# Two groups of sorted batches, with the neighbouring attention's slots laid beside the expert tiles

**Profiler page.** How to read it: one execution, slowest core, us unless ns; L and a number is a source line. 1 busy time by engine, 2 the same in 40 slices (tenths; PEclk the granted TensorE clock), 3 DMA queues, 4 the chain that set the end, 5 groups by cost and what they waited for, 6 DMA issues and landing times. The chain is left out here.

```text
span 2768.4 us, 59333 instructions
## 1 busy us (share of the span) xinstructions
PE 2373.1 (86%) x18207; PEld 1302.6 (47%) x18207; DVE 1801.2 (65%) x7878; ACT 1679.5 (61%) x2766; POOL 1758.0 (64%) x2114
## 2 busy tenths in 40 slices
PE   1589999999966957999999999958999999999497
PEld 1234444444436833454544545433444444444387
DVE  2668888888832217776767677637888888886122
ACT  1267877787753423655656565535777777777243
POOL 7478989889543444444545443266889898884344
PEclk9999999999988977999999999977999999999699
DMA  2234334243316846465655646223343433431385
GB/s 71 68 78 104 83 93 103 80 106 89 80 37 199 241 116 146 106 137 114 128 123 112 129 110 134 47 62 73 80 104 81 104 94 82 107 86 46 105 245 180
DMA packets 229165, 296.52 MB, mean 107 GB/s; under 512 B 25220, under 2 KB 193611, under 8 KB 219632
## 3 DMA queue, kind: packets, MB, share of 16 engines
q1 hardware_dynamic: 217024, 264.45, 40.3%
q0 software_dynamic: 11392, 27.36, 2.9%
q10 hardware_dynamic: 432, 0.92, 0.1%
HBM read 211.03 MB, written 83.97 MB: 107 GB/s over the span
## 5 line engine op out<-in xcount | busy, mean ns | idle before, releaser
L1420 DVE CUSTOM_DVE_ANT_0 masked<-ps_max,con 128x512 bf16<-128x512 f32 (+3 forms) x3072 | 1395.9, 487 | 470.2 <-PE ps_max L1152 447.7
L822 ACT ACTIVATE probs<-ps_scores 128x1024 f32<-128x1024 f32 x960 | 972.7, 1019 | 407.9 <-PE ps_scores L1137 233.7
L1152 PE MATMUL ps_max<-kstack,qstack 112*128 112x512 bf16 (+3 forms) x3072 | 782.3, 310 | 68.9 <-DVE mx L1420 61.4
L619 POOL TENSOR_SCALAR_AFFINE_SELECT probs<-probs 128x512 f32<-128x512 f32 x768 | 477.6, 637 | 443.7 <-ACT probs L822 442.2
L1134 PE MATMUL ps_scores<-qstack,kstack 113*128 113x512 bf16 (+3 forms) x3072 | 671.1, 300 | 66.5 <-ACT probs L822 45.3
L1174 PE MATMUL ps_pv<-probs,vones 128*18 128x512 f32 (+3 forms) x6144 | 527.9, 439 | 4.4 <-POOL probs L619 4.4
L1152 PEld LDWEIGHTS ps_max<-kstack,qstack 112*128 112x128 bf16 x3072 | 260.9, 100 | 546.9 <-DVE mx L1420 401.3
L1134 PEld LDWEIGHTS ps_scores<-qstack,kstack 113*128 113x128 bf16 x3072 | 279.1, 98 | 218.4 <-ACT probs L822 48.1
L1137 PE MATMUL ps_scores<-qrope,krope 128*128 128x512 bf16 (+3 forms) x1024 | 271.9, 300 | 0.0
L1420 DVE DVE_READ_ACCUMULATOR2_ANT mx<- 128x1 f32 x3072 | 252.1, 82 | 0.0
L1174 PEld LDWEIGHTS ps_pv<-probs,vones 128*18 128x18 f32 x6144 | 123.1, 96 | 232.9 <-issue 199.9
(11 more groups left out here) (158 smaller groups left out, 3010.7 us busy)
## 6 DMA issues: line engine op xcount, KB each, us to landing
probs<-wexp_dram SPq DMA_DIRECT2D x70, 578.0 KB
kstack<-k_dram SPq DMA_DIRECT2D x576, 64.0 KB
q_dram<-qparts SPq DMA_DIRECT2D x48, 384.0 KB, 2.6
k_dram<-kparts SPq DMA_DIRECT2D x48, 384.0 KB, 2.5
qstack<-q_dram SPq DMA_DIRECT2D x96, 192.0 KB
tok<-sorted_dram SPq DMA_DIRECT2D x70, 257.0 KB, 3.1
qstack<-r_dram SPq DMA_DIRECT2D x64, 256.0 KB
kstack<-r_dram SPq DMA_DIRECT2D x64, 256.0 KB
```

The source lines that it names most:

```text
L619: last = pool.affine_select(out=v, in_=v, compare_op=ALU.is_ge, fill=0.0, base=0, pattern=[[0, 4], [1, P]], channel_multiplier=-1)
L822: act.activation(probs[quad % 2][:, piece, :], ps_scores[c % 2][:, :], ACT.Exp, scale=s["scale"])\
L1152: last = pe.matmul(ps[:, k * width:(k + 1) * width], qstack[par][0:s["krows"], h + k, i * P:(i + 1) * P], kstack[par][0:s["krows"], h + k, ...
L1420: last = dve.tensor_tensor_reduce(masked[n % 2][:, k * width:(k + 1) * width], ps_max[n % 2][:, k * width:(k + 1) * width], const("mask")[ ...
```

**Old kernel.**

| what | before |
|---|---|
| median of 3 runs | 2768.58 us (2768.31 to 2781.01) |
| the profiled execution | 2770.16 us, its span 2768.4 us |
| busy: TensorE / VectorE / ScalarE / GpSimd | 86% / 65% / 61% / 64% |
| mean granted TensorE clock | 0.952 |
| TensorE busy in 775:800, 800:825, 850:875 us | 23.43, 11.80, 21.86 of 25 us |
| TensorE busy in 1000:1025, 1050:1075, 1075:1100 us | 7.31, 17.93, 22.06 of 25 us |
| TensorE busy in 1775:1800, 1800:1825, 1875:1900, 1900:1925 us | 24.52, 21.89, 20.64, 22.46 of 25 us |
| granted clock in 1800:1825, 1875:1900, 1900:1925 us | 0.94, 0.57, 0.86 |
| TensorE busy in 2525:2550, 2550:2575, 2600:2625, 2625:2650 us | 23.70, 18.94, 10.69, 24.55 of 25 us |

**Reference program.**

```python
x = x + 0.5 * ffn(layernorm(x))
x = x + attn(layernorm(x))
x = x + 0.5 * ffn(layernorm(x))
# ffn: an attention and a mixture of experts, 16 heads of 8, causal
def ffn(x):
    x = x + mla_attention(rmsnorm(x, norm1_w), Wq, Wdkv, Wuk, Wuv, Wo, ln_g, ln_b)
    return x + moe(rmsnorm(x, norm2_w), gate_w, gate_b, W1, b1, W2, b2)
# moe: the one expert of 4 that argmax(x @ gate_w.T + gate_b) picks: 128 -> 512, relu, -> 128
# attn: 16 heads of 8 plus one rope key of 32 shared by the heads, causal, then W_o
```

**Change tried.** The 16 batches are sorted in two groups of 8, each with its own region, counters and plan, so the first group's 19 tiles can begin before the last batches are scattered; a stage has 38 tiles. Beside each tile every engine walks two slots of the drain of the attention before, from slot 8 after its last batch's scores; in e1, from tile 21 on, it walks three slots of a2's prologue beside each tile. A tile's results in PSUM move into the two score buffers, with one buffer for up and one shared by the turned rows and down (two each before). The third attention begins 80 slots before the second ends, in place of 40. Its zeroing of stale rows is spread over four places a batch. Core of the diff (of the expert loops only the new lines; ScalarE's changes in the same way):

```diff
-AHEAD = 2
+AHEAD = 4
...
-CAP = B * T + ROWS
+GROUPS = 2
+GROUP = B // GROUPS
+CAP = GROUP * T + ROWS
 CAP_TILES = CAP // ROWS
-TILES = B * T // ROWS + E - 1
-SORTED = E * CAP
+TILES = GROUP * T // ROWS + E - 1
+STAGE = GROUPS * TILES
+SORTED = GROUPS * E * CAP
+LOADED_AHEAD = 2
+DRAIN_FROM = 8
+DRAIN_SLOTS, AHEAD_SLOTS = 2, 3
+AHEAD_FROM = TILES + 2
+PLAN_STEP, PLAN_SLOT, TAILS_SLOT = B - 1, 4, 8
+PLAN_TILE, TAILS_TILE, FOLD_TILE = 8, 9, 15
+ZERO_AT = (-30, -29), (-20, -19)
...
-        e1 = phase(exp_sems, before=a1, base=lambda n: 0, dst=x1_dram)
+        e1 = phase(exp_sems, before=a1, stage=0, dst=x1_dram)
...
+        def drain_beside(s, step, i):
+
+            attn = s["before"]
+            at = SLOTS * B + DRAIN_FROM + DRAIN_SLOTS * i
+            if i >= 0:
+                slots_between(attn, step, at, min(at + DRAIN_SLOTS, SLOTS * (B - 1) + attn["last_at"] + 1))
+
+        def prologue_beside(s, step, i):
+
+            at = s["first_at"] + AHEAD_SLOTS * (i - AHEAD_FROM)
+            if i >= AHEAD_FROM:
+                slots_between(s, step, at, min(at + AHEAD_SLOTS, 0))
+
+        def rest_of_attention(eng, s, step, after, after_step):
+
+            ahead = STAGE + 1 - AHEAD_FROM
+            slots_between(s, step, min(s["first_at"] + AHEAD_SLOTS * ahead, 0), 0)
             begin(eng, s)
-            for t in range(start, stop):
-                if after is None or t < stop - AHEAD:
-                    step(t, t % 2)
-                    continue
-                if t == stop - AHEAD:
-                    begin_ahead(eng, after)
-                for slot in range(SLOTS):
-                    step(t, t % 2, [slot])
-                    step_ahead(after, after_step, t - (stop - AHEAD), [slot])
+            stop = SLOTS * (B - 1) + s["last_at"] + 1
+            stop += -stop % SLOTS
+            for at in range(0, stop):
+                slots_between(s, step, at, at + 1)
+                n = at - SLOTS * B
+                if n >= after["first_at"]:
+                    hand_over(eng, n)
+                    slots_between(after, after_step, n, n + 1)
...
+            def load_tile(i):
+
+                g, j = divmod(i, TILES)
+                n = s["stage"] * STAGE + i
+                attn = s["before"]
+                if j == 0:
+                    wait_alone(sp, attn["scattered"], STORE * NT * (attn["first"] + GROUP * (g + 1)), spare)
+                    wait_alone(sp, wexp_made, STORE * WEXP_DMAS, spare)
+                    wait_alone(sp, tails_set, (s["stage"] * GROUPS + g + 1) * STORE * E * TB, spare)
+                    wait_alone(sp, s["plan_link"], (s["stage"] * GROUPS + g + 1) * PLAN_LINKS, spare)
+                row = sp.value_load(plan[g][0:1, 0, j:j + 1], min_val=0, max_val=LAST_TILE)
+                if n >= TOKBUFS:
+                    wait_alone(sp, s["y_ready"], 2 * (n - TOKBUFS + 1), spare)
+                sp.dma_start(tok[n % TOKBUFS][:, :, :], place_of(row)).then_inc(s[f"tok_in{n % TOKBUFS}"], 16)
+                e = sp.value_load(plan[g][0:1, 1, j:j + 1], min_val=0, max_val=E - 1)
+                if i == 0:
+                    wait_alone(sp, attn["pv_ready"], 3 * (QUADS * (attn["first"] + B - 1) + 3), spare)
+                if n >= WBUFS:
+                    wait_alone(sp, s["y_ready"], 2 * (n - WBUFS + 1), spare)
+                sp.dma_start(wexp[n % WBUFS], wexp_dram[bass.ds(e, 1), :, :].rearrange("o p c -> p (o c)"))\
+                    .then_inc(s[f"w_in{n % WBUFS}"], 16)
+
+            for i in range(LOADED_AHEAD):
+                load_tile(i)
+            for i in range(0, STAGE + 1):
+                if i + LOADED_AHEAD < STAGE:
+                    load_tile(i + LOADED_AHEAD)
+                drain_beside(s, drain, i)
+                if prologue:
+                    if i == AHEAD_FROM:
+                        tiles_stored(sp, s, 1)
+                        after_drain(sp, a2)
+                    prologue_beside(a2, prologue, i)
...
+        def pool_experts(pool, s, drain, prologue):
+
             rows = s["dst"].rearrange("b t d -> (b t) d")
+            for i in range(0, STAGE + 1):
+                if i >= 1:
+                    n = s["stage"] * STAGE + i - 1
+                    wait_alone(pool, s["y_ready"], 2 * (n + 1), spare)
+                    for k in range(TB):
+                        pool.indirect_dma_start(rows, bass.IndirectOffsetOnAxis(targets[n % YBUFS][:, k:k + 1], 0),
+                                                yexp[n % YBUFS][:, k, :], None, bounds_check=B * T - 1, oob_is_err=False)\
+                            .then_inc(s[f"y_out{n % YBUFS}"], 16)
+                drain_beside(s, drain, i)
+                if TAILS_TILE <= i < TAILS_TILE + E * TB:
+                    s["before"]["clear_tail"](s["before"], 1, i - TAILS_TILE)
+                if prologue:
+                    if i == AHEAD_FROM:
+                        after_drain(pool, a2)
+                    prologue_beside(a2, prologue, i)
...
+        def pe_experts(pe, s, drain, prologue):
+            first = s["stage"] * STAGE
+
+            def turn(n):
+                name = f"tok_in{n % TOKBUFS}"
+                pe.wait_ge(s[name], STORE * (n // TOKBUFS + 1))
+                if n >= 1:
+                    pe.wait_ge(s["tT_taken"], n)
                 for i in range(TB):
+                    last = pe.transpose(ps_turned[:, i * P:(i + 1) * P], tok[n % TOKBUFS][:, i, 0:D], ident)
                 last.then_inc(s["tT_ready"], 1)
 
+            def up(n):
+                name = f"w_in{n % WBUFS}"
+                pe.wait_ge(s[name], STORE * (n // WBUFS + 1))
+                pe.wait_ge(s["tT_taken"], n + 1)
+                if n >= 1:
+                    pe.wait_ge(s["relu_done"], HK * n)
                 for m in range(HK):
+                    pe.matmul(ps_up[:, m * ROWS:(m + 1) * ROWS], wexp[n % WBUFS][:, W1_AT + m * P:W1_AT + (m + 1) * P],
+                              turned[n % TURNED], start=True, stop=True).then_inc(s["up_ready"], 1)
+
+            def down(n):
+                if n >= 1:
+                    pe.wait_ge(s["tile_link"], 2 * (n - 1) + 1)
                 for i in range(TB):
                     for k in range(HK):
                         if i == 0:
+                            pe.wait_ge(s["relu_done"], HK * n + k + 1)
+                        last = pe.matmul(ps_down[:, i * D:(i + 1) * D], hidden[n % 2][:, k, i * P:(i + 1) * P],
+                                         wexp[n % WBUFS][:, W2_AT + k * D:W2_AT + (k + 1) * D], start=(k == 0), stop=(k == HK - 1))
                 last.then_inc(s["down_ready"], 1)
 
+            pe.wait_ge(s["before"]["exp_done"], NCH * (s["before"]["first"] + B))
+            for i in range(-1, STAGE + 1):
+                if 0 <= i < STAGE:
+                    up(first + i)
+                if i + 1 < STAGE:
+                    turn(first + i + 1)
+                if i >= 1:
+                    down(first + i - 1)
+                drain_beside(s, drain, i)
+                if prologue:
+                    if i == FOLD_TILE:
+                        pe.wait_ge(loaded_late, STORE * LATE_LOADS)
+                        pe.wait_ge(a1["av_taken"], PAIRS * B)
+                        pe.transpose(ps_pv[:, 0:P], wt("akv"), ident).then_inc(joined, 1)
+                    if i == FOLD_TILE + 1:
+                        pe.wait_ge(joined, 2)
+                        pe.wait_ge(a1["max_taken"], NMAX * B)
+                        pe.matmul(ps_max[0][:, 0:UP_N], headsT[:, 0:P], up_weights, start=True, stop=True).then_inc(joined, 1)
+                    if i == AHEAD_FROM:
+                        pe.wait_ge(joined, 8)
+                        after_drain(pe, a2)
+                    prologue_beside(a2, prologue, i)
...
+            def finish(n, g, j):
+
+                tok_name, name, out_name = f"tok_in{n % TOKBUFS}", f"w_in{n % WBUFS}", f"y_out{n % YBUFS}"
+                y, row, rows_left = yexp[n % YBUFS], tok[n % TOKBUFS], plan_f[g][:, 2, :]
+                dve.wait_ge(s[tok_name], STORE * (n // TOKBUFS + 1))
+                dve.wait_ge(s[name], STORE * (n // WBUFS + 1))
+                dve.wait_ge(s["down_ready"], n + 1)
+                if n >= YBUFS:
+                    dve.wait_ge(s[out_name], STORE * TB * (n // YBUFS))
+                b2 = wexp[n % WBUFS][:, B2_AT:WROW].rearrange("p (o d) -> p o d", o=1).broadcast_to([P, TB, D])
+                dve.tensor_tensor(y, ps_down.rearrange("p (i d) -> p i d", i=TB), b2, ALU.add).then_inc(s["tile_link"], 1)
+                if n:
+                    dve.wait_ge(s["y_ready"], 2 * n)
                 dve.tensor_scalar(beyond[:, :], lanes[:, :], rows_left[:, j:j + 1], float(SKIP), ALU.is_ge, ALU.mult)\
                     .then_inc(s["tile_link"], 1)
+                dve.wait_ge(s["tile_link"], 2 * (n + 1))
                 dve.scalar_tensor_tensor(y, y, 0.5, row[:, :, D:2 * D], ALU.mult, ALU.add).then_inc(s["y_ready"], 1)
```

(117 more changed lines are left out.)

258 lines of the change are left out of this document (100 added, 158 removed).

**After the run.** Change in run time: -2.5%.

The changed kernel took 2708.14 us (median, 2700.4 to 2710.2) against 2771.54 us of the kernel before on the same chip. The ratio is 0.9752, 95% interval 0.9733 to 0.9770: faster by 2.3 to 2.7%, some 63 us by the medians.

The account below looks back on a forecast made before the run. TensorE was taken to set the pace in steady attention, with nearly empty joins on the path to the end. Savings in first stage, second join and last stage: 2768.6 - 54 - 35 - 29 = 2650 us, range 2605 to 2705.

Parts of the forecast that it names:

- The joins are nearly empty and lie on the path to the end.: Where stages join: TensorE busy as little as 0.69 us in 825:850, and all the savings lie on the path to the end.
- The second join gives 35 us, since slots of both attentions share the engines.: Second attention's tail, about 125 us with 65 of TensorE work: 35 of 60 idle us back, each slot waiting for both attentions.
- The PSUM buffers, halved, cost nothing.: Expert stages: a tile's PSUM buffers are halved, which the order on TensorE hides.
- The last stage becomes 184 us, 29 less.: Last expert stage: 213 us become 8 + 68 + 25 x 4.0 + 8 = 184, 29 less.
- The first stage becomes 221 us, 54 less.: From 275 us: start 8, 13 drain tiles at 5.2, 8 bare at 4.0, 17 prologue at 6.0, 11 left.
- The strongest way to slower: Slot chains add to tiles: stages 292 and 216 us, third attention gains nothing, end at 2788 us; chance of slower 0.04.
- Loads of the attention's key and query stacks on top of the tiles' loads slow both.: First stage's prologue tiles, 6.0 us each: stack loads at DMA share 0.66 come on top of the tiles' 0.83.

**Why the prediction was half right.**

The measured gain (2708.14 against 2771.54 us, ratio 0.9752, 0.9733 to 0.9770) has one main source and two lesser ones. **Starting the third attention 80 slots before the second ends, in place of 40, brings 37 us**: put back alone, the kernel took 2743.45 us, ratio 0.9884. The drain beside the tiles, with the two groups that it needs, brings 28 us: with these alone the ratio was 0.9897. The prologue beside the first stage's tiles brings about 9 us by the ratios and 7 by the profiled spans: without it the ratio was 0.9784, with an interval (0.9752 to 0.9815) that overlaps, so that it may also be nothing.

The forecast was 2650 us (118 us less than 2768.6, range 2605 to 2705). The direction was right and 53% of the gain came. The median lies 3 us above the range as it was written; the ratio times 2768.58 us, the time that the forecast started from, is 2700 us, inside it near its upper end. By the profiled spans 56 us of the gain are missing: 34 in the first expert stage with its joins, 17 in the last stage, 9 in the second join, while the first attention gave 3.5 us that nobody had counted. Point by point (a1, a2, a3 are the three attentions, in order):

- **The joins are nearly empty and lie on the path to the end.** Right. From a2's last exponential to a3's first the time went from 77.9 to 2.1 us.
- **The second join gives 35 us, since slots of both attentions share the engines.** Right for the earlier start: 37 us by the run that undid it. By the traces a2 took 33.9 us more, and all of that went away with the earlier start. The stretch as a whole, a2 to the end of a3, gained only 25.8 us, since a3 took 16.1 us more at its two ends, and most of that stayed when the start was put back.
- **The PSUM buffers, halved, cost nothing.** Not contradicted: with the prologue taken from beside the tiles, bare tiles came every 3.7 us, against 3.9 before. Whether the single buffers cost something beside slots was not tested.
- **The last stage becomes 184 us, 29 less.** Mis-sized, mostly in the gain: it took 192.7 us, 11.9 less (187 to 193 us in the five kernels in which this stage is the same, so 12 to 18 less). The forecast counted 213 us for it before; cut at a3's last exponential as here, it was 204.6 us, which is 8 of the missing 17 us. Drain tiles were cheaper than the 5.2 us forecast (60.2 us for 13, 4.6 each). The start was dearer: 21.3 us from the last exponential to the first tile's targets, not 8 us. By the trace the last products, eight slots that stay in front, and the first tile's whole chain come there one behind the other, at a mean clock of 0.76. The second group's first tile came 12.7 us behind the one before. Its load waits for the last of eight clearings (indirect stores over the rows behind each expert's last), one to a tile; with two to a tile TensorE's wait of 7.2 us was gone, and the tiles of this stage took 153.5 us, against 158.2 to 162.9 us with one.
- **The first stage becomes 221 us, 54 less. This is the step that failed**: 259.1 us, 20.4 less. Three of its terms were too small. The 17 tiles with prologue slots, put at 6.0 us, took 7.2 us each (123 us in place of 102); the start took 23.7 us in place of 8; what is left behind the tiles 17.7 in place of 11. The forecast named the chains between engines, and allowed 2.0 us a tile for them and the loads together. A slot also costs what TensorE waits in it, since the next tile's matmuls stand behind the slot's in program order, and the half clock after such a wait: TensorE stood idle 33.3 of the 123.1 us, at a mean clock of 0.86, where the last 17 tiles without slots took 62.2 us with 1.9 idle at clock 1.00. Both parts were shown. With GpSimd's slots put ahead of its stores, TensorE's waits for it fell from 10.4 to 2.1 us and the stage to 242.2 us. With three long waits of this stage filled by needless matmuls, the up product behind a wait took 1.89 in place of 3.62 us, the stage 252.9 us and the kernel 2697.54 us. The largest part of the idle time, 10.8 us for VectorE's maxima, was only read from the trace. Why the start took 23.7 us was not tested either.
- **The strongest way to slower: slot chains add to the tiles, drain tiles at 7.6 and prologue tiles at 7.9 us.** It came true by halves: prologue tiles took 7.2 us, close to it, and drain tiles 4.5 and 4.6 us, far from it. Its sum also has a slip: its own terms give 284 us for the first stage, not the 292 written, and so about 2780 us in place of 2788.
- **Loads of the attention's key and query stacks on top of the tiles' loads slow both.** Not seen as a cost in the changed kernel: in the first join TensorE waited 3.4 us for weights, and 6.7 of the 8.6 us for rows are one wait, the one behind the clearings. With GpSimd's order turned there was one wait of 4.9 us for rows, in a stretch whose first 25 us had a DMA share of 0.95; its cause is open.
- **Not in the forecast: the ends of a1 and a3.** From the first exponential of its last batch to the last, a1 took 35.9 us in place of 28.0, and a3 35.6 in place of 28.0. The first group's plan (21 links on VectorE) and its eight clearings on GpSimd now stand there, and TensorE waited up to 4.0 us for GpSimd's masks; that they are the cause was read from the traces, not tested. In a1 the first two batches took 83 in place of 91 us, which pays that back, and its first exponential came 3.9 us earlier, so that a1 ended 3.5 us earlier. A3's first batch took 9.3 us more, 5.6 with the start put back; its cause is open.

The Trainium skill, in "TensorE: Matmul & The Clock Gate", section "Loop structure matters more than you think", says that TensorE's clock falls to half when a long wait stands between matmuls, and gives a loop that waits for a DMA as its example. The trace agrees (3.62 us for an up product behind 4.98 us idle, 1.89 us with the wait filled), and shows that a wait for another engine does the same.

**What to carry to other kernels.**

Work laid beside a bound stage in program order isn't free even where its engines have room: ask for each slot which engine it waits for, and what stands ahead of that work in the other engine's queue. Put short work that the busiest engine waits for ahead of stores that it doesn't wait for; here that alone brought 17 us of span, although VectorE then waited for the stores, once for 9.06 us. Look at what a transfer that opens a second half waits for last: met four tiles earlier, it was worth 5 to 9 us in one stage and nothing in the other. Here two attentions whose phases differ filled each other better (37 us) than an attention and a stage that is already full (7 to 9 us).

**What the hardware showed.**

- Behind a wait of 5 us TensorE's float32 matmuls of 256 columns ran at half speed (granted clock 0.50 in 932.7 to 937.0 us), and with the wait filled at full speed (1.00). 38 matmuls that nobody reads made the first join 6 us shorter; 16 in the last stage showed no gain. I had counted the clock as full in the expert stages, as it was in the kernel before (1.00 in 862:996).
- An indirect store of 128 rows holds GpSimd's queue for about 1.3 us with 0.99 us of it busy (starts at 2605.92 and 2607.21 us), so two stores and a clearing take about 3.9 us, no less than a bare tile of 3.7 us:

```profile
2604.42 0.97 POOL L675 DMA_INDIRECT sorted_dram<-nothing,tail  x1 [0.30 <-issue]
...
2605.92 0.99 POOL L844 DMA_INDIRECT out<-probs,targets  x1 [0.53 <-issue]
...
2607.21 0.99 POOL L844 DMA_INDIRECT out<-probs,targets  x1 [0.30 <-issue]
...
2609.41 0.97 POOL L675 DMA_INDIRECT sorted_dram<-nothing,tail  x1 [1.21 <-DVE targets L1634]
```

The last clearing starts at 2609.41 us, and the load that waits for it is issued at 2613.39 us.

- A tiny VectorE instruction can be held by GpSimd's elementwise work. In the changed kernel one on 128x2 values (76 in all, median 0.22 us) took 2.58 us and ended with the second of two GpSimd instructions that ran over it, at 1008.8 to 1008.9 us; TensorE's longest wait for VectorE's maxima, 4.8 us, ends soon behind it, at 1011.01 us:

```profile
1006.28 2.58 DVE L1630 TENSOR_SCALAR beyond<-lanes,plan_f 128x2 f32<-128x2 f32 x1
...
1006.44 1.28 POOL L794 TENSOR_TENSOR full<-rot 64x512 f32<-64x512 f32 x1
1007.66 1.17 POOL L705 TENSOR_TENSOR kparts<-rest,kparts 128x512 bf16<-128x512 f32 x1
```

With GpSimd's order turned the same pair of GpSimd instructions stretched such an instruction to 2.34 and 2.11 us, each time to its own end. No run removed the pair, so what it costs the kernel is open.
